# Matrix-LSTM attention with a mixture-of-experts FFN: another order of the head, other PSUM banks for the first batches, and ScalarE clearing one plane

### Which function is being tuned?

```python
xn = layernorm(x)                                   # q; k = v = ctx
gate_in = concat([xn, ctx, ctx])
itilde = gate_in @ Wi_w.T + Wi_b
ftilde = gate_in @ Wf_w.T + Wf_b
csum = cumsum(log_sigmoid(ftilde), -1)
Dt = where(tril, csum[..., :, None] - csum[..., None, :], -inf) + itilde[..., None, :]
max_d = max(Dt, -1)
Ct = (q @ k.T) * exp(Dt - max_d) / sqrt(16)         # per head
Ht = Ct @ v / (maximum(abs(sum(Ct, -1)), exp(-max_d)) + 1e-6)
x = x + groupnorm(Ht) * gn_w + gn_b
y = layernorm(x)
x = x + sum_top2(w_e * (silu(y @ w1_e) @ w2_e)) \
      + sigmoid(y @ gate) * (silu(y @ g) * (y @ u)) @ down
```

### What was edited?

The calls of the head get another order on TensorE, VectorE, ScalarE and in SyncE's queue. On VectorE `gate_tokens(0)` and half 0's chain come ahead of `normalise(1)` and of half 1's gates, the first batches' `weigh_scores` come among half 1's chain, and `normalise(3)` goes to ScalarE. On TensorE `turn_gates(0)`, `scores(0, 0)` and others come earlier, and `turn_gates(1)` and `turn_factors(1)` come later. GpSimd clears `qblk` planes 1 and 2 before its first root; plane 3, which it cleared too, is cleared by a ScalarE activation with scale 0. `scores(0..3, 1)` use the bank `pO[1]` in place of `pO[0]`, and the factors of half 1 use `pO[0]` in place of `pO[1]`, with the waits to match. SyncE issues the rows of half 0 before the FFN's weights.

```diff
--- before.py
+++ after.py
@@ -165,12 +165,12 @@
             return pH[t] if b < EARLY else pD[t]
 
         def scores_bank(b, t):
-            return pO[0] if b < EARLY and t else pS
+            return pO[1] if b < EARLY and t else pS
 
         QBANK = (pH[0], pO[0], pH[0], pO[0])
         CBANK = (pH[1], pO[1], pH[1], pO[1])
         ROWS = (pP, pO[0])
-        FACT = (pC, pO[1])
+        FACT = (pC, pO[0])
 
         consts_in, gatew_in, bias_in, gn_in, ffn_in = sem("consts_in"), sem("gatew_in"), sem("bias_in"), \
             sem("gn_in"), sem("ffn_in")
@@ -179,7 +179,8 @@
         m_in, q_in = sem("m_in"), [sem(f"q_in{i}") for i in range(B // 2)]
         outer_in, w1_in, out_done = sem("outer_in"), sem("w1_in"), sem("out_done")
         g_in = [sem(f"g_in{b}") for b in range(B)]
-        zeros_set, zeros_late, ones_set = sem("zeros_set"), sem("zeros_late"), sem("ones_set")
+        zeros_set, zeros_late, zeros_last, ones_set = sem("zeros_set"), sem("zeros_late"), sem("zeros_last"), \
+            sem("ones_set")
         stats1_ready, var1_ready, rstd1_ready = sem("stats1_ready"), sem("var1_ready"), sem("rstd1_ready")
         shift1_ready = [sem(f"shift1_ready{g}") for g in range(NG)]
         q_ready = [sem(f"q_ready{g}") for g in range(NG)]
@@ -260,7 +261,8 @@
 
             def q_planes(i, part):
                 if i % 2:
-                    sp.wait_ge(zeros_late, QB - 1)
+                    sp.wait_ge(zeros_late, 2)
+                    sp.wait_ge(zeros_last, 1)
                 else:
                     sp.wait_ge(zeros_set, 1)
                     sp.wait_ge(zeros_late, 1)
@@ -337,12 +339,12 @@
             load_norm()
             q_planes(0, 0)
             q_planes(0, 1)
+            m_rows(0)
+            m_row(0)
+            g_rows(0)
+            g_rows(1)
+            load_up()
             load_down()
-            load_up()
-            g_rows(0)
-            m_rows(0)
-            g_rows(1)
-            m_row(0)
             q_planes(1, 0)
             q_planes(1, 1)
             m_rows(1)
@@ -471,14 +473,14 @@
             G.memset(ti[0:C, 0, :, :], 0.0).then_inc(ones_set, 1)
             G.memset(gtok[:, :, :, COUNT[0]:ROW0[1] // H], 0.0).then_inc(ones_set, 1)
             clear_planes(1)
+            clear_planes(2)
             root(0)
             shift(0)
             root(1)
             root(2)
             shift(2)
-            clear_planes(2)
-            clear_planes(3)
             root(3)
+            shift(3)
             g_planes(0)
             weighted_values(0)
             weighted_values(1)
@@ -539,6 +541,11 @@
         def _(act):
             A = nc.scalar
 
+            def clear_last_planes():
+                act.wait_ge(consts_in, 16)
+                A.activation(qblk[:, QB - 1].rearrange("p a h s -> p (a h s)").bitcast(f32),
+                             one.to_broadcast([P, 2 * H * S // 2]), ACT.Copy, scale=0.0).then_inc(zeros_last, 1)
+
             def exp_table():
                 A.preload_act_table_set("natural_log_exp_and_others")
 
@@ -656,6 +663,7 @@
             act.dma_start(wg[0:H, :], wi_d).then_inc(gatew_in, 16)
             act.dma_start(wg[H:2 * H, :], wf_d).then_inc(gatew_in, 16)
             exp_table()
+            clear_last_planes()
             ctx_high(0)
             normalise(0)
             ctx_high(1)
@@ -665,26 +673,27 @@
             q_copy(0)
             centred(1)
             normalise(2)
+            magnitude(0)
+            softplus(0)
             q_high(1)
             ctx_high(3)
-            magnitude(0)
+            normalise(3)
             q_copy(1)
-            softplus(0)
             q_high(2)
+            factors(0)
             centred(2)
-            centred(3)
+            floor_factor(0)
             q_high(3)
             q_copy(2)
-            factors(0)
+            centred(3)
             q_copy(3)
-            floor_factor(0)
+            decay(0, 0)
+            decay(0, 1)
             magnitude(1)
             softplus(1)
-            decay(0, 0)
-            decay(0, 1)
-            factors(1)
             decay(1, 0)
             decay(1, 1)
+            factors(1)
             floor_factor(1)
             w1_high()
             square(0)
@@ -863,7 +872,7 @@
                 pe.wait_ge(fac_ready, hf + 1)
                 pe.wait_ge(em_ready, hf + 1)
                 if hf:
-                    pe.wait_ge(vx_ready, NG)
+                    pe.wait_ge(gg_ready, 2)
                 else:
                     pe.wait_ge(wgT_copied, 1)
                 parts = [em[r, 0:P], em[r, P:S], wq[r, 0:P], wq[r, P:S],
@@ -907,7 +916,7 @@
                 elif b:
                     pe.wait_ge(ct_ready, TPB * (b - 1) + t + 1)
                 elif t:
-                    pe.wait_ge(gg_ready, 2)
+                    pe.wait_ge(vx_ready, NG)
                 scored[0] += 1
                 for i, (u, v) in enumerate(PAIR):
                     for half in range(2):
@@ -1007,9 +1016,9 @@
                     pe.wait_ge(acc_ready, n - 1)
                 elif n == 0:
                     pe.wait_ge(ffn_in, 16 * 4)
+                    pe.wait_ge(tok_ready, 2)
+                else:
                     pe.wait_ge(ct_ready, TPB * EARLY)
-                else:
-                    pe.wait_ge(tok_ready, 2)
                 if n < NF * NS - 1:
                     for t in range(GRP):
                         ins = pe.matmul(pO[n % 2][:, t * P:(t + 1) * P], hh[:, e, t * P:(t + 1) * P], w2[:, e],
@@ -1035,36 +1044,36 @@
             turn_ctx(2)
             centre(1)
             gates(0, 0)
+            turn_gates(0)
             turn_q(1)
             turn_ctx(3)
-            turn_gates(0)
             turn_q(2)
             gates(1, 1)
             centre(2)
+            turn_q(3)
+            turn_factors(0)
             centre(3)
-            turn_q(3)
             gates(1, 2)
             gates(1, 3)
-            turn_gates(1)
-            turn_factors(0)
             pairs(0, 0)
             pairs(0, 1)
             states(0)
+            scores(0, 0)
+            turn_gates(1)
+            scores(0, 1)
             pairs(1, 0)
             pairs(1, 1)
-            scores(0, 0)
             inter(0)
-            scores(0, 1)
-            turn_factors(1)
             states(1)
             intra(0, 0)
             scores(1, 0)
             intra(0, 1)
             scores(1, 1)
             inter(1)
+            intra(1, 0)
+            turn_factors(1)
             pairs(2, 0)
             pairs(2, 1)
-            intra(1, 0)
             intra(1, 1)
             scores(2, 0)
             scores(2, 1)
@@ -1514,45 +1523,44 @@
             moments(2)
             ctx_low(1)
             q_low(0)
+            ctx_low(2)
+            gate_tokens(0)
             normalise(1)
-            ctx_low(2)
             stats(3)
-            gate_tokens(0)
             moments(3)
-            q_low(1)
-            ctx_low(3)
             forget(0)
-            normalise(3)
             cumulate(0)
-            q_low(2)
             log_gate(0)
             running_max(0)
+            q_low(1)
+            m_high(0)
+            m_low(0)
+            max_of_decay(0)
+            q_low(2)
+            ctx_low(3)
             q_low(3)
-            m_high(0)
+            token_factors(0)
             gate_tokens(1)
-            max_of_decay(0)
-            m_low(0)
+            masked_states(0)
+            weigh_scores(0, 0)
             forget(1)
-            token_factors(0)
             cumulate(1)
-            split_router()
+            weigh_scores(0, 1)
+            between(0)
             log_gate(1)
             running_max(1)
             m_high(1)
-            masked_states(0)
+            masked_states(1)
+            m_low(1)
+            weigh_scores(1, 0)
             max_of_decay(1)
-            m_low(1)
-            weigh_scores(0, 0)
-            between(0)
-            weigh_scores(0, 1)
+            sums(0)
+            weigh_scores(1, 1)
+            between(1)
+            denominator(0)
+            variance(0)
             token_factors(1)
-            masked_states(1)
-            weigh_scores(1, 0)
-            sums(0)
-            denominator(0)
-            weigh_scores(1, 1)
-            variance(0)
-            between(1)
+            split_router()
             refine_root(0)
             sums(1)
             weigh_scores(2, 0)
```

### What did one profiled run look like?

One profiled execution on the slowest core, in us unless ns is written; L12 is line 12 of the kernel. 1 busy time (PEld: TensorE's weight loads), 2 busy tenths in 40 slices (PEclk: granted clock), 3 DMA queues, 4 the chain that ended last, 5 costly groups with the idle time before them and its releaser, 6 DMA issues. The chain is left out here.

```text
span 153.9 us, 4090 instructions
## 1 busy us (share of the span) xinstructions
PE 130.5 (85%) x1379; PEld 95.3 (62%) x1379; DVE 132.2 (86%) x511; ACT 82.2 (53%) x159; POOL 63.4 (41%) x129
## 2 busy tenths in 40 slices
PE   0384593579999998799999999978999999999991
PEld 0263483435775665355687767756777878778770
DVE  4699999679598889999989999999999997796773
ACT  3269198468044116727899805795873244744320
POOL 8319326198988568975923122426200000000000
PEclk9999567559999879999999999999999999999999
DMA  4999366021111002000000000000200020002002
GB/s 145 286 271 229 71 169 159 12 44 33 19 38 42 9 18 51 8 8 0 0 4 6 0 0 4 0 0 0 75 0 0 2 72 0 2 0 72 0 0 68
DMA packets 13284, 7.38 MB, mean 48 GB/s; under 512 B 1696, under 2 KB 12976, under 8 KB 13264
## 3 DMA queue, kind: packets, MB, share of 16 engines
q1 hardware_dynamic: 12816, 6.83, 18.2%
q10 hardware_dynamic: 448, 0.30, 0.6%
HBM read 4.83 MB, written 1.05 MB: 38 GB/s over the span
## 5 line engine op out<-in xcount | busy, mean ns | idle before, releaser
L1500 DVE SCALAR_TENSOR_TENSOR xs<-bank,comb,xs 128x128 f32<-128x128 f32 x128 | 35.9, 342 | 5.5 <-PE bank L1015 5.4
L1015 PEld LDWEIGHTS bank<-w,hh 128*128 128x128 f32 x280 | 35.5, 191 | 6.4 <-issue 1.6
L1015 PE MATMUL bank<-w,hh 128*128 128x128 f32 x280 | 37.3, 278 | 0.6 <-DVE xs L1500 0.4
L996 PE MATMUL bank<-xnT,w 128*128 128x512 f16 x120 | 31.5, 379 | 0.9 <-DVE hh L1481 0.9
L653 ACT ACTIVATE hh<-bank 128x512 f32<-128x512 f32 x36 | 21.0, 594 | 19.6 <-PE bank L996 19.4
L960 PEld LDWEIGHTS bank<-vx,ct 64*64 64x64 f32 x512 | 16.2, 134 | 4.3 <-issue 2.7
L960 PE MATMUL bank<-vx,ct 64*64 64x17 f32 x512 | 17.8, 208 | 0.2 <-DVE ct L1336 0.2
L996 PEld LDWEIGHTS bank<-xnT,w 128*128 128x128 f16 x120 | 11.3, 98 | 8.2 <-issue 1.7
L409 POOL TENSOR_TENSOR kw<-vx,tok 128x128 f32<-128x128 f32 x32 | 12.6, 425 | 5.8 <-DVE tok L1326 3.4
L916 PE MATMUL bank<-qblk,kT 128*64 128x512 f16 x96 | 14.2, 410 | 0.6 <-issue 0.4
L1336 DVE SCALAR_TENSOR_TENSOR ct<-bank,dd 128x512 f32<-128x512 f32 x16 | 10.9, 685 | 2.0 <-PE bank L916 1.6
(11 more groups left out here) (135 smaller groups left out, 232.6 us busy)
## 6 DMA issues: line engine op xcount, KB each, us to landing
xs<-in_x SPq DMA_DIRECT2D x4, 256.0 KB, 5.7
cx<-in_ctx SPq DMA_DIRECT2D x4, 256.0 KB, 6.0
qblk<-qT SPq DMA_DIRECT2D x32, 32.0 KB, 2.0
w<-in_w SPq DMA_DIRECT2D x2, 512.0 KB, 4.5
mr<-in_mr SPq DMA_DIRECT2D x2, 384.0 KB, 7.1
out<-xs SPq DMA_DIRECT2D x3, 256.0 KB, 2.3
gl<-in_gl SPq DMA_DIRECT2D x1, 384.0 KB, 5.3
mr<-pm SPq DMA_DIRECT2D x12, 8.0 KB, 1.9
```

Source lines behind the costliest of these rows:

```text
L996: ins = pe.matmul(pH[e % 2][:, :], w12[:, u, e], xnT2[:, f % 2, v], start=(i == 0), stop=(i == 2))
L1015: ins = pe.matmul(pO[n % 2][:, t * P:(t + 1) * P], hh[:, e, t * P:(t + 1) * P], w2[:, e], start=True, stop=True)
L1500: ins = V.scalar_tensor_tensor(ob[:, a], src[:, t * P:(t + 1) * P], comb[:, f % 2, t, e:e + 1], (ob if e else x2)[:, a], ALU.mult, ALU.add)
```

### How fast was the old version?

| | before |
|---|---|
| time, median of 3 runs | 155.69 us (155.32 to 156.74) |
| profiled execution: time / span | 155.67 us / 153.9 us |
| granted TensorE clock, mean | 0.933 |
| TensorE busy | 130.5 us (85%) |
| VectorE busy | 132.2 us (86%) |
| ScalarE busy | 82.2 us (53%) |
| GpSimd busy | 63.4 us (41%) |

### What was predicted before the run?

VectorE was taken to set the pace in the head, and both TensorE and VectorE to be full from 80 to 110 us. Gains of 3.0 and 1.2 minus 1.0 made 3.2 us, so 152.5 us, range 149.8 to 155.6.

### Did it help?

Run time went up by 3.1%.

| | before | after |
|---|---|---|
| time, median | 155.5 us (155.1 to 156.74, 4 runs) | 160.55 us (159.81 to 160.98, 4 runs) |
| ratio | 1 | 1.0306, 95% interval 1.0232 to 1.0379 |
| span of the profiled execution | 153.9 us | 158.0 us |
| granted TensorE clock, mean | 0.933 | 0.903 |
| TensorE / VectorE busy | 130.5 / 132.2 us | 137.5 / 129.4 us |

What follows compares the result with a forecast made beforehand.

Steps and rivals of the forecast that it cites:

- The slow normalisation: Head, VectorE: the four operations of `normalise(1)`, slowed by GpSimd's clearing, lose about 3.0 us, and TensorE's 3.47 us wait goes.
- The order of half 0: Head: half 0's gate copy moves from 18.32 to about 14 us, first `pairs` near 28 us; 1.2 us gained.
- Half 1 later: Half 1's gates turned only after `scores(0, 0)`, so batch 2's rows come later and give back about 1 us.
- What the head gains should reach the end nearly whole: From 80 to 110 us TensorE and VectorE stay busy about 28.5 of 30 us, so the head's gain survives.
- The strongest way to the other side: Half 1's late gates starve batches 2 and 3 of rows and factors by 5+ us: 157.5 us; slower over 1%: 0.11.

### Why was the prediction wrong?

The forecast was 152.5 us (149.8 to 155.6) with 0.70 for faster; it became 160.55 us, 3.06% slower. **The main cause is the place that half 1's chain (the gates of batches 2 to 7) got in the order, and it acts in two ways, each of which alone holds the kernel near 160 us.** It put a stop of 2.19 us into TensorE's work, behind which the clock stood at its lower level for 17.1 us; and it brought half 1's factors 6.98 us later, which held up GpSimd's list and through it VectorE and TensorE. With the stop alone filled by matmuls that nobody reads the time was 160.34 us, with half 1's chain alone put back on TensorE and VectorE 161.52 us, with both 156.21 us, a ratio of 0.9986 (0.9936 to 1.0035) to the kernel before. The two are not wholly apart: with the stop alone filled, the late factors brought a new stop of 2.97 us, behind which the clock was low again from 56.2 to 66.4 us.

- **The slow normalisation, forecast to give 3.0 us because GpSimd's clearing slows it: right.** The four operations of `normalise(1)` took 4.35 us (12.67 to 17.02 us; the forecast's row from 12.93 us holds three of them) while GpSimd cleared two planes (3.54 us from 13.08 us), and take 1.11 us with the clearing elsewhere. The Trainium skill's page "SBUF — State Buffer", section "Who interferes with whom", says that VectorE in a two-port mode and GpSimd contend for a shared port pair, and that `tensor_scalar` can be in such a mode; these two durations agree with it, though they do not show which port it is. With the clearing moved alone in the kernel before, the time was 153.89 us beside 156.3 us: by the medians most of the 3.0 us reached the end there.
- **The order of half 0, forecast to give 1.2 us more: the head start came, and was not kept.** No row stood behind the 1.2 us. The first `pairs` came at 25.94 us (I had said 28, before 31.61), the first weighted scores at 30.29 us (I had said 32, before 36.58). But the first batch's `sums` (VectorE's step at the end of a batch) came at 40.31 us, and with only the clearing moved at 40.44 us (42.17 us before): by then the order was worth 0.13 us in these traces.
- **Half 1 later, forecast to cost 1.0 us: this term failed.** I had put the price of turning half 1's gates behind `scores(0, 0)` at about 1 us. Its factors were copied at 45.41 us and not 38.43 us. I had looked only at when batch 2's rows would come. What is queued behind the factors on another engine was left out: GpSimd does `weighted_values(2)` and `(3)` and the weight halves before `residual(0)`, VectorE's `token_stats(0)` waits for that, and `between(2)` and `states(3)` stand behind it. With the stop filled, `token_stats(0)` waited 3.27 us and `states(3)` 2.97 us, and the third batch's `sums` came 2.43 us later than in the kernel before; with `residual(0)` moved ahead as well, the ratio went from 1.0267 to 1.0057.
- **"What the head gains should reach the end nearly whole": this step failed too.** It rested on the stretch from 80 to 110 us, which did keep its length (TensorE busy for 28.84 us in place of 28.48); the loss was made before 58 us. The changed kernel does 158 matmuls from 36.5 to 53.6 us at 1.2 GHz, where the kernel before did 272 at a mean clock of 0.97. I had the low clock of the head on the page before me and no term for it. Before, the low stretch from 25.1 to 35.3 us lay over waits (TensorE busy 6.54 of 10.20 us); the new order drew work up, and the stop, in which TensorE's `states(1)` waits for VectorE's `between(0)`, brought a low stretch where TensorE had no waits to hide it in.
- **The strongest way to the other side** was that half 1's late gates starve batches 2 and 3 of rows and factors, with 157.5 us. That was one of the two ways, by another road: the factors held up GpSimd's list, and batch 2's `pairs` did not wait. The clock I had not named, and the time lay 3 us above that figure.

Open is the rest: the kernel with both repairs contains the clearing, worth 2.4 us alone, and is only 0.4 us under the kernel before by the medians. No run shows where the other 2 us went.

The Trainium skill's page "TensorE: Matmul & The Clock Gate", section "What's actually happening", puts TensorE at 1.2 GHz after idling and at 2.4 GHz when it is kept busy. The traces agree that the fall comes behind a stop: 0.02 us busy in 2.20 us, then the lower level from 36.5 to 53.6 us, and with the stop filled the clock stays at 1.00 over that stretch. The way back is less plain in them: the 17.10 us from 36.5 us on are busy in the profile from end to end, and all of it went by at half speed.

### What carries over to other kernels?

When an order is changed, price every consumer of what becomes later, on the in-order engines that seem to have time above all: GpSimd was busy 41% of the span and still passed the delay on. A stop of 2 us on TensorE can cost much more than 2 us (with half 1's chain put back, filling a stop of 2.60 us took the time from 161.52 to 156.21 us), so ask where the granted clock will be low and what work lies there. When one repair brings nothing, lift the second limit with the first still lifted before dropping either: here each repair alone measured as worthless, and both together gave back the 3%.

### What did the runs show of the hardware?

- A TensorE stop of 2.19 us (2.60 us in the kernel with half 1's chain put back) was followed, about 2 us after work had begun again, by the lower clock for 17.1 us (14 us), although the records show TensorE busy throughout. Matmuls that nobody reads, eight in the one (2.05 us in the records) and nine in the other (2.27 us), kept the clock at 1.00 over the same stretch in the traced executions.
- A stop of 1.52 us, in the changed kernel with `weigh_scores(0, 1)` and `between(0)` moved ahead of half 1's chain, ended at 41.60 us; the lower clock followed from 41.7 to 51.9 us, with TensorE busy for all of it.
- Filling a stop of 3.10 us up to 19.3 us as well shortened the low stretch of the head (6.8 us in place of 10.3 us in the changed kernel) and brought no time: 160.25 us beside 160.34 us.
- The mean granted clock differs between executions of one kernel: seven of the kernel before, all between 155.05 and 156.45 us, had 0.923 to 0.967. Ten of the kernel with both repairs had 0.903 to 0.956, and there the four at 0.903 to 0.911 took 158.13 to 160.77 us, the others at most 156.40 us. How long the low stretches last is thus not settled by the program alone.
- Moving only `residual(0)` ahead in GpSimd's list raised the changed kernel's time from 160.55 to 164.21 us, at mean clocks of 0.872 to 0.893 in place of 0.903 to 0.908; the reason stays open.
